# Products of constant tiles on TensorE while it waits in the two norms, at the first heads of layer 0 and at the tail of layer 1

## The diff under test

`keep_busy(times)` issues float16 products of 128 by 128 constant weights (`c_wq`) with 512 constant columns (`m_w1`) into PSUM bank 5, which nobody reads; it waits for nothing. One product follows every unit of "norm" and "ln"; six stand after the first two content products of a turn; in layer 1 six stand in each of the rounds 18 and 19, in round 19 ahead of `c_project(7)`; four stand behind the last round. That is 51 products a turn.

```diff
@@ def fill(name)
                             a_pos(pe, u, LETTERS, BANKS)
+                            if name in ("norm", "ln"):
+                                keep_busy(1)
+
+                    def keep_busy(times):
+
+                        for _ in range(times):
+                            pe.matmul(bank(5), split["c_wq"][:, 0, 0:P], split["m_w1"][:, 0, 0:S], start=True, stop=True)
@@
                     a_content(0, 0)
                     a_content(0, 1)
+                    keep_busy(6)
                     for s_ in range(AH_):
@@ for s_ in range(-5, CH + 4)
                         if 0 <= t < CH:
                             c_transpose(t, 3)
+                        if s_ >= CH + 2:
+                            keep_busy(6)
                         if s_ >= 5 and s_ % 2:
                             c_project((s_ - 5) // 2)
+                    keep_busy(4)
```

## The computation

```python
x = L0_attn_x
x = x + _L0_attn_ref(_layernorm(x), ...)   # 16 heads of 8, relative positions:
#   content = (q + u) k^T ; pos = relative_shift((q + v) p^T)
#   head = softmax((content + pos) * scale) v ; head @ Wo + bo
x = x + _L0_ffn_ref(_layernorm(x), ...)    # one-head attention, then 8 experts:
#   y = sum_e gates_e * (relu(x W1_e + b1_e) W2_e + b2_e) ; x + y
x = x + _L1_attn_ref(_layernorm(x), ...)   # 16 heads of 64, rotary, causal
x = x + _L1_ffn_ref(_layernorm(x), ...)    # probs[:, 7] * (gelu(x W1_7 + b1_7) W2_7 + b2_7)
return x
```

## Where the time went without the edit

| what | value |
|---|---|
| time, median of 3 (lowest, highest) | 2912.96 us (2907.40, 2916.55) |
| the profiled execution's own time, its span | 2918.02 us, 2916.2 us |
| PE, ACT, DVE, POOL busy | 85%, 62%, 62%, 25% of the span |
| mean granted clock of TensorE | 0.898 |
| granted clock, 590 to 600 us ("norm") | 0.56 |
| granted clock, 650 to 680 us (experts) | 1.00 |
| granted clock, 720 to 800 us (layer 1's attention) | 1.00 |
| granted clock, 820 to 830 us (tail, turn's end) | 0.84 |
| granted clock, 830 to 840 us (first heads of the next turn) | 0.50 |

### Its profile

The page is one execution under the profiler, slowest core; times in us unless marked ns, Lnnn a source line. Parts: engine busy times, 40 slices in busy tenths (PEclk is TensorE's granted clock), DMA queues, the critical chain, the costliest instruction groups (busy, mean ns, idle before and its releaser), DMA issues. The chain is left out here.

```text
span 2916.2 us, 47549 instructions
## 1 busy us (share of the span) xinstructions
PE 2487.0 (85%) x17080; PEld 1475.2 (51%) x17080; DVE 1820.4 (62%) x4938; ACT 1822.3 (62%) x3624; POOL 718.1 (25%) x737
## 2 busy tenths in 40 slices
PE   3588897888978989789988889798897998888997
PEld 1254554555644555445545456455564455544554
DVE  3475575755856666665757558575675666576574
ACT  3375666755767656766558556676575765576654
POOL 2000262013600244002530026101350024400262
PEclk8598899988988989899889889899898898988899
DMA  4853303433034320533125330333304432153300
GB/s 158 328 180 139 163 2 106 134 163 127 30 118 147 135 101 30 167 150 141 44 70 170 127 163 1 107 133 163 127 30 133 150 127 91 34 178 155 154 10 33
DMA packets 105489, 343.90 MB, mean 118 GB/s; under 512 B 7304, under 2 KB 18192, under 8 KB 86544
## 3 DMA queue, kind: packets, MB, share of 16 engines
q1 hardware_dynamic: 105232, 340.60, 31.1%
HBM read 149.48 MB, written 191.10 MB: 117 GB/s over the span
## 5 line engine op out<-in xcount | busy, mean ns | idle before, releaser
L733 ACT ACTIVATE v<-ps,mx 128x512 f32<-128x512 f32 x512 | 338.4, 692 | 165.5 <-DVE mx L940 165.2
L1245 PE MATMUL ps<-k_ident,v 128*128 128x128 f32 x2048 | 310.0, 299 | 39.9 <-ACT v L733 14.4
L1245 PEld LDWEIGHTS ps<-k_ident,v 128*128 128x128 f32 x2048 | 250.1, 153 | 167.8 <-ACT v L733 47.9
L871 ACT ACTIVATE pt<-pt,mn 128x128 f32<-128x128 f32 (+3 forms) x512 | 279.7, 550 | 0.0
L674 POOL TENSOR_TENSOR pt<-pt 128x512 f16<-128x512 f32 x128 | 147.9, 1156 | 527.0 <-ACT pt L844 527.0
L940 DVE CUSTOM_DVE_ANT_0 ps<-ps,work 128x512 f32<-128x512 f32 x352 | 236.3, 710 | 53.8 <-PE ps L1233 53.7
L469 PE MATMUL ps<-pz,qv 32*128 32x128 f16 (+2 forms) x864 | 228.0, 298 | 36.0 <-DVE work L487 13.6
L464 PE MATMUL ps<-pz,qv 32*128 32x128 f16 (+1 forms) x864 | 227.5, 300 | 35.3 <-DVE v L487 12.5
L1143 DVE CUSTOM_DVE_ANT_0 pt<-ps,k_mask_s 128x128 f32<-128x128 f32 (+3 forms) x512 | 227.6, 487 | 42.0 <-PE ps L1481 37.9
L1233 PE MATMUL ps<-ks,qu 32*128 32x512 f16 x512 | 141.4, 422 | 129.6 <-ACT v L733 70.5
L1165 DVE COPY ext<-ps 128x384 f32<-128x384 f32 (+2 forms) x384 | 158.6, 418 | 131.4 <-PE ps L1505 131.4
(11 more groups left out here) (228 smaller groups left out, 5821.3 us busy)
## 6 DMA issues: line engine op xcount, KB each, us to landing
spill<-ext SPq DMA_DIRECT2D x72, 1280.0 KB, 4.5
work<-spill SPq DMA_DIRECT2D x90, 1024.0 KB, 5.1
spill<-v SPq DMA_DIRECT2D x36, 1280.0 KB, 4.4
spill<-work SPq DMA_DIRECT2D x36, 1280.0 KB, 5.0
ext<-spill SPq DMA_DIRECT2D x40, 1024.0 KB, 5.1
pt<-in_m_w SPq DMA_DIRECT2D x2, 2048.0 KB, 14.0
xin<-in_x SPq DMA_DIRECT2D x9, 256.0 KB, 3.5
out<-xo SPq DMA_DIRECT2D x9, 256.0 KB, 2.6
```

The source lines that it names most:

```text
L733: act.activation(scores[h % 2][:, i, :], bank((i + 2) % 4), ACT.Exp, bias=mx[:, h % 2, i, 0:1], scale=-1.0).then_inc(sem["a_exp_act"], 1)
L871: act.activation(p_, p_, ACT.Exp, bias=mn[:, h % 4, i:i + 1], scale=-1.0, accum_out=total[:, h % 4, i:i + 1]).then_inc(sem["c_exp_act"], 1)
L1245: last = pe.transpose(bank(4 + j % 2)[:, blk(i)], scores[h % 2][:, i, blk(j)], ident[:])
```

## A guess before measuring

It took TensorE's half clock after partly idle spells to hold up four stretches of a turn. "ln" minus 2.5, "norm" minus 0.7, heads minus 0.6, tail plus 1.8 and 0.2: minus 1.8 us a turn, eight turns minus 14: 2899 us, range 2876 to 2924.

## Timing with the edit

The kernel now needs 3.4% more time.

The changed kernel took 3013.79 us (median of four, 2998.77 to 3024.78) against 2914.76 us before (four runs): a ratio of 1.0336, 95% interval 1.0303 to 1.0368. It is slower by some 98 us, about 12 us a turn of the loop. Times are medians, while ratios and their intervals compare the means of the fast executions: one of the four of experiment 1, 3017.32 us, counts as slow and is left out of its ratio, though its trace is the one that was kept.

A forecast was written before the change was run, and what follows sets the result against it.

The forecast's parts named there:

- With a product behind each unit TensorE is nearly never idle, so the clock is full after at most some 4 us: In "ln": a product behind each unit leaves TensorE nearly never idle, giving full clock after at most some 4 us.
- A unit with its product takes 0.86 us at half clock: In "norm", entered at low clock: five units with products at 0.86 us instead of 0.63, costing 1.1 us.
- plus 0.5 for the units: In "norm": five units at 0.86 instead of 0.63 cost 1.1 us, seven at 0.55 give 0.6 back.
- The gain behind "norm" at full clock: Behind "norm": transposes and query projection give 1.2 us, within minus 0.7 us for "norm" in all.
- "ln": full clock after some 4 us, and minus 2.5 us: "ln" and behind: fill sheds about 1 us, transposes 0.4, first rotary projections about 1.3; sum minus 2.5 us.
- The tail: End of turn: twelve products delay the last projection, plus 1.8 us; the four behind it add 0.2.
- The first heads: Six products cost 2.6 us, over half hidden by VectorE's work; earlier rise gives transposes some 2 us: minus 0.6.
- The way to the other side: "norm" and "ln" never regain the clock: 29 units at about 0.22 us more, 2977 us; slower by over 0.3%: chance 0.22.

The follow-up runs named there:

- experiment 1: Changed kernel without the products at the first heads and the tail, keeping the 29 of "norm" and "ln": 3005.51 us, ratio 1.0272 to the kernel before.

## Review

### Why the prediction was wrong

The prediction was 2899 us, faster; the time is 3013.79, slower by 3.4%. A unit, here, is one bank of the next turn's position products, copied out by ScalarE; 12 of them stand in the wait "norm" and 17 in the wait "ln". The main cause is that a product behind each unit of these two made TensorE the pace-setter at half clock, 1.07 us for a unit and its product where a unit alone had taken 0.62 to 0.64, and that this mixture did not bring the clock back: these two stretches are 9.4 of the 14.0 us that most turns lost. With these 29 products a turn alone the kernel was 2.7% slower; with the same 29 and 11 more, 7 behind the units ahead of "norm" and 4 ahead of "ln", so that "norm" was entered at full clock, it was 0.4% faster.

- **With a product behind each unit TensorE is nearly never idle, so the clock is full after at most some 4 us.** This step failed. In six of eight turns TensorE ran through 12.6 us of "norm" without a gap at a granted clock of 0.50. The prediction took continuous work for sufficient and named no row that showed it. The Trainium skill, "TensorE: Matmul & The Clock Gate", Part 1, says that the throttled state is the default and that activity, how busy the engine has been lately, releases it. For a block of twelve products ahead of the units of "norm" this case agrees (full clock 2 us after its start); for one product behind each unit it does not, if busy is read as the profile's busy time, and the measurement decides. With two products behind each unit the clock did rise, within 2 us. What it is in the mixture that holds the clock down, the units' 32 rows, the changes of tile or something else, was not isolated.
- **A unit with its product takes 0.86 us at half clock.** Mis-sized: it was 1.07 to 1.08. Both the unit and the product take 0.54 us instead of 0.43, about 0.1 us for each change between a tile of 32 rows and one of 128. At full clock both together take 0.65 us, where the prediction had 0.55, the pace of ScalarE's copies. So even its gain within the units was not there: "norm" at full clock took 7.54 us against 7.44 before. In most turns it stayed at half and took 5.2 us more, where the prediction had plus 0.5 for the units.
- **The gain behind "norm" at full clock.** The prediction gave 1.2 us to the transposes and the query projection behind "norm". In the turns with full clock that stretch was 1.6 us shorter, but these were two of eight; in the others it was 1.1 us longer.
- **"ln": full clock after some 4 us, and minus 2.5 us from the units, the transposes and the first rotary projections.** In the third turn TensorE had a gap of 0.95 us after the second unit that the products did not close; the clock, full at the first unit, fell some 3 us later and stayed at half for 27 us. The stretch with "ln" took 4.2 us more in place of 2.5 less.
- **The tail: plus 1.8 us, and 0.2 for the four products at the end.** The size held: 2.60 us of products less the 0.70 us for which the last projection used to wait is 1.9, and with the products at heads and tail alone the last stretch of a turn grew by 1.75 us; the four cost nothing visible.
- **The first heads: minus 0.6 us.** Wrong in sign. VectorE's third maximum of a turn waited 1.22 us for its scores, which stand behind 2.7 us of products, and the stretch from the end of a turn to the next "norm" was 1.7 us longer on the mean; no turn showed it shorter than before by the 2 us that an earlier rise was to give.
- **The way to the other side** was named, two norms that never win the clock back, with 0.22 us a unit and 2977 us. It is what happened, with 0.44 us a unit in "norm", at 3014 us. The chance of 0.22 for a slower kernel was too low: the trace before already had TensorE at half clock through "norm" with 6.31 of 7.44 us busy, and a stretch that is 85% busy without ever being lifted was a reason to doubt that the last 15% would do it.

Shown by runs: that columns at half clock make most of the cost (with 128 columns instead of 512 and the same count, 2924 us instead of 3006); that with one product behind each unit the level at entry decides for "norm" (with products ahead of it as well: 7.54 us in all turns, 2908 us). Open: why turns 1 and 6 of the changed kernel entered "norm" at full clock. In turn 6 the clock had fallen 17.7 us ahead of "norm" and was back 3.4 us later, where in the others it fell some 2 us ahead; the instructions are the same.

### What to carry to other kernels

In this kernel, work added to hold TensorE's clock up paid only where it began while the clock was still up, ahead of the first gaps; started after the fall, it was paid at half clock, and even where it lifted the clock (a block of twelve, or two products a unit) the kernel stayed 1.8 to 1.9% slower. The best form found gained 0.4%. Price such work at half clock against the pace of the engine that sets the stretch, changes between tile heights included, and let no filler stand before an instruction that the end of a loop turn waits for. The mean granted clock did not show the failure, 0.898 before and after; the clock in windows of 2 us did.

### What the runs showed of the hardware

- The clock that a stretch ran at depended on the clock at its start: the same sequence of units and products ran at 0.50 for 12.6 us when entered at 0.50, and at 1.00 for 7.54 us when entered at 1.00, with TensorE busy throughout in both.
- Two 512-column products behind each unit lifted the clock where one did not, so more filler took less time (10.8 against 12.6 us in "norm", one execution).
- A TensorE busy nearly all the time did not always keep a full clock: with 128-column products two turns entered "norm" at 1.00 and fell to 0.50 after 2.8 us, with TensorE busy for 7.4 to 7.5 of 7.6 us.
- Changing between a 32-row and a 128-row tile costs about 0.1 us on TensorE at either clock: 0.54 instead of 0.43 us at half, 0.32 instead of 0.21 at full.
- Removing gaps well ahead of a stretch changed where the clock fell later: with the early products the stretch with "ln" took 72.9 us in some turns and 76.9 in others, and the longer ones had spells at half clock of 10 us around the residual and of 3.4 us among the last experts, which the shorter ones had not.
